# Two bursts of weighted sums per step instead of four, in a software-pipelined attention stage

**Profile.** The page is one execution under the profiler, slowest core; times in us unless marked ns, Lnnn a source line. Parts: engine busy times, 40 slices in busy tenths (PEclk is TensorE's granted clock), DMA queues, the critical chain, the costliest instruction groups (busy, mean ns, idle before and its releaser), DMA issues.

```text
span 1695.9 us, 48447 instructions
## 1 busy us (share of the span) xinstructions
PE 1478.4 (87%) x13174; PEld 1223.8 (72%) x13175; DVE 1297.5 (77%) x3778; ACT 1059.8 (62%) x2437; POOL 1143.3 (67%) x1640
## 2 busy tenths in 40 slices
PE   2999999999999749999479999999999974999980
PEld 1687778777777538888357777777777753999970
DVE  4789999999999745555267999999999965555544
ACT  3577777777777626666347777777777762555540
POOL 4357777777777747777535787787878774666660
PEclk9999999999999959999779999999999996999995
DMA  6111212121212033333122223222222212322219
GB/s 185 55 55 59 70 56 70 55 69 56 68 57 68 21 104 97 96 96 109 56 75 72 83 79 85 72 85 74 82 79 76 76 48 89 89 87 84 85 42 296
DMA packets 150457, 138.38 MB, mean 82 GB/s; under 512 B 23566, under 2 KB 139164, under 8 KB 150368
## 3 DMA queue, kind: packets, MB, share of 16 engines
q1 hardware_dynamic: 131808, 102.36, 21.8%
q0 software_dynamic: 17408, 33.87, 6.1%
q10 hardware_dynamic: 1152, 1.07, 0.2%
HBM read 46.58 MB, written 42.37 MB: 52 GB/s over the span
## 4 chain that ended last, share of the span: by engine, by line
PE 46%; DVE 21%; issue 15%; POOL 8%; DMA 4%; SPq 3%; ACT 2%; DVEq 1%; POOLq 0%; ACTq 0%
DVE neg_max L1114 8%; PE ps L832 7%; PE ps L967 6%; PE ps L846 6%; PE ps L807 6%; POOL back_dram L594 4%; PE ps L805 4%; PE ps L983 4%; SPq L397 2%; PE ps L975 2%; PE ps L896 2%; DVE m_pad L1149 2%; POOL rows_dram L543 1%; DMA probs<-back_dram 1%; DVE stats L1047 1%
## 5 line engine op out<-in xcount | busy, mean ns | idle before, releaser
L634 ACT ACTIVATE probs<-ps 128x512 f32<-128x512 f32 x768 | 453.6, 603 | 138.6 <-PE ps L832 129.2
L1114 DVE TENSOR_REDUCE neg_max<-ps 128x4 f32<-128x512 f32 x768 | 503.0, 680 | 20.2 <-PE ps L807 17.5
L807 PE MATMUL ps<-kz,q_stack 96*128 96x512 f32 x768 | 422.6, 554 | 0.0
L551 POOL TENSOR_SCALAR_AFFINE_SELECT probs<-probs 128x512 f32<-128x512 f32 x512 | 319.6, 640 | 146.0 <-ACT probs L634 140.3
L594 POOL DMA_INDIRECT back_dram<-probs x288 | 283.2, 983 | 159.2 <-issue 118.5
L832 PEld LDWEIGHTS ps<-q_stack,kz 128*128 128x128 f32 x2048 | 332.2, 191 | 54.0 <-ACT probs L634 11.5
L832 PE MATMUL ps<-q_stack,kz 128*128 128x256 f32 (+1 forms) x2048 | 358.2, 277 | 2.6 <-ACT probs L634 1.6
L543 POOL DMA_INDIRECT rows_dram<-x_row,row_at x256 | 261.8, 1023 | 50.9 <-issue 47.6
L846 PE MATMUL ps<-probs,v_pad 128*32 128x256 f32 (+1 forms) x4096 | 219.5, 332 | 3.3 <-POOL probs L551 3.3
L805 PE MATMUL ps<-mask_b,ident_b 128*128 128x512 bf16 x512 | 201.4, 393 | 14.1 <-DMA kz<-halves 7.7
L983 PE MATMUL ps<-w_down,probs 128*128 x1152 | 159.3, 281 | 6.1 <-ACT probs L724 4.6
(11 more groups left out here) (173 smaller groups left out, 3154.2 us busy)
## 6 DMA issues: line engine op xcount, KB each, us to landing
kz<-halves SPq DMA_DIRECT2D x768, 32.0 KB
q_stack<-halves SPq DMA_DIRECT2D x192, 128.0 KB
probs<-rows_dram SPq DMA_DIRECT2D x144, 130.0 KB
y_back<-back_dram SPq DMA_DIRECT2D x64, 128.0 KB
probs<-back_dram SPq DMA_DIRECT2D x16, 512.0 KB, 6.9
back_dram<-probs POOLq DMA_INDIRECT x288
rows_dram<-x_row,row_at POOLq DMA_INDIRECT x256, 2.4
out<-X SPq DMA_DIRECT2D x8, 512.0 KB, 6.1
```

The costliest lines, as they stand in the source:

```text
L551: nc.gpsimd.affine_select(out=view, in_=view, compare_op=ALU.is_ge, fill=0.0, base=0, pattern=[[0, SLOTS], [1, P]], channel_multiplier=-1) ...
L634: nc.scalar.activation(dst, ps[:, BT[u % 2], :].rearrange("p (c q) -> p c q", q=SEQ if kind < 2 else P), ACT.Exp, scale=SCALE)\
L807: nc.tensor.matmul(bank, q_stack[0:96, b.ring, g, qt * P:(qt + 1) * P], kz[0:96, b.ring, g * SLOTS:(g + 1) * SLOTS, kt * P:(kt + 1) * P], ...
L1114: nc.vector.tensor_reduce(neg_max[:, b.ring, kind, g * SLOTS:(g + 1) * SLOTS], ps[:, BS[u % 3], :].rearrange("p (c k) -> p c k", c=SLOTS), ...
```

**Starting point.**

- median of 3 runs: 1700.09 us (1699.32 to 1700.18)
- the profiled execution: 1697.62 us, span 1695.9 us
- TensorE matmuls (PE): 1478.4 us busy, 87%
- VectorE (DVE): 1297.5 us, 77%
- GpSimd (POOL): 1143.3 us, 67%
- ScalarE (ACT): 1059.8 us, 62%
- weighted sums, L846: x4096, 219.5 us busy
- transposed scores, L832: x2048, 358.2 us busy
- scores, L807: x768, 422.6 us busy

**Computes.**

```python
qkv = (encodings @ attn_W + attn_b).reshape(b, n, H, 3 * HS).transpose(0, 2, 1, 3)
q, k, v = jnp.split(qkv, 3, axis=-1)
scores = jnp.einsum('bhki,bhqi->bhkq', k, q) / math.sqrt(HS)
scores = jnp.where(mask, scores, jnp.float32(NEG_INF))
prob = jax.nn.softmax(scores, axis=2)
combined = jnp.einsum('bhkq,bhkl->bhql', prob, v)      # the weighted sums
out = combined.transpose(0, 2, 1, 3).reshape(b, n, d) @ out_W + out_b
x = x + out
# then x = x + experts(layernorm(x)), the best 2 of 8 experts for each token
```

**Change tried.** The bursts of groups 0 and 1 are both issued in slot 5, and those of groups 2 and 3 both in slot 11. Each still waits for its own group's probabilities, and each still signals `pv_ok`.

```diff
-                    if slot in (2, 5, 8, 11) and b3.exists:
-
-                        g = (slot - 2) // 3
+                    for g in ((0, 1), (2, 3))[slot // 6] if slot in (5, 11) and b3.exists else ():
+
                         after(pe, S["p_sel"], b3, 2 * GROUPS, 2 * g + 2, base)
                         if g == 0:
                             after(pe, S["v_ok"], b3, 1, 1, base)
```

**Estimate beforehand.** In the attention stages TensorE and VectorE together were taken to hold the kernel. A new wait of 29 us, less most of 9 us in layer 0 and perhaps 14 in layer 1, left +6: 1706 us, between 1690 and 1722.

**Effect.**

| | before | after |
|---|---|---|
| median | 1699.99 us (4 runs) | 1717.85 us (4 runs, 1717.6 to 1719.92) |
| the profiled execution | 1697.62 us, span 1695.9 us | 1719.92 us, span 1718.1 us |
| TensorE busy | 1478.4 us, 87% | 1480.6 us, 86% |

A forecast was written before the change was run, and what follows sets the result against it.

The forecast's parts named there:

- The new wait: Slot 8, both layers: without its burst, TensorE waits for ScalarE's copy of the maxima, 64 steps x 0.45 = 29 us.
- What comes back later: Later in each step TensorE waits less: most of 9 us back in layer 0, perhaps 14 in layer 1.
- its old waits: TensorE's idle time, 0.27 us a step in layer 0 (VectorE's last queries piece), 0.64 in layer 1 (normed tile, others).
- The way to the other side: 128 joined bursts save up to 26 us of tile-shape changes; half counting, wait mostly covered: 1690 us; faster, chance 0.27.

**Why the prediction was right, and which of its terms were off.**

**What set the outcome.** In slot 8 TensorE bridged ScalarE with the burst of weighted sums: behind the transposes of the maxima ScalarE copies them for 1.02 us, and in layer 0 it then has an exponential of 0.32 us and the exponentials of the scores in its queue. Without that burst TensorE reaches the next transposed scores early and waits. In layer 0 the scores of slot 11 start 3.46 us after the transposes in both kernels, so the 0.79 us of the burst are not won there, while the burst is still to be done in slot 11. With that one burst moved and the other left in slot 2, layer 0 took 529.9 us instead of 513.6; with both moved 529.2, so layer 0 holds 15.6 us of the loss and layer 1 only 2.5. A spare burst put into the empty place in slot 8 of the changed kernel cost 0.95 us in layer 0, and 20.8 us in the kernel before. That pair of runs shows directly that TensorE waits there in layer 0.

**The direction and the place: right.** The forecast was 1706 us, between 1690 and 1722, slower, because of a wait for ScalarE's copy. The kernel took 1717.85 us, and the wait for the copy appeared in every step of layer 0 between 100 and 500 us (7.9 us, 23 times, where there was none). The change in time was three times the forecast one, 17.9 us instead of 6.

**The new wait: right for the copy, and right in sum by luck.** The prediction took 0.45 us in each of 64 steps, 29 us, and looked at the copy alone. The copy did cost 0.44 us a step in layer 0 (the scores of slot 9 start 1.63 us after the transposes of the maxima; the 1.98 of the kernel before, less the burst's 0.79, would be 1.19) and about as much in layer 1. Behind it the queued exponentials hold the PSUM banks, which the prediction left out: by slot 11 the whole 0.79 us are gone in layer 0, and 0.52 in layer 1 (3.19 us without the burst, 3.46 less 0.79 = 2.67 if nothing waited). The joined burst in slot 11, which its sum left out too, gives 0.15 back. Up to the scores of slot 0 TensorE lost 0.64 us a step in layer 0 (6.30 us instead of 5.66) and 0.37 us in layer 1 (6.03), over 31 steps each 19.8 and 11.5 us, 31 in sum.

**What comes back later: the term that was mis-sized.** The prediction took 9 us back from layer 0 and 14 from layer 1, since TensorE would reach its old waits later. In layer 0, 19.8 us became 15.6, so 4.2 came back (3.5 with the burst of slot 8 moved alone). The old wait there is for the queries. It ends a chain that TensorE's own matmuls of slot 5 start, and from these to the transposes it was 3.36 us before and 3.26 after: the wait moved along with TensorE, and fell only from 6.5 to 4.1 us in 400. A wait of 3.1 us for VectorE's reductions appeared too, which neither move alone shows. In layer 1, 11.5 us became 2.5, so 9.0 came back. With the burst of slot 8 moved alone it was 14.4 there, as the prediction had it: layer 1 then took 503.1 us, 2.9 less than before. The sum with these numbers is 31.3 - 13.2 = 18.1 us, and the medians differ by 17.9. That they meet so closely is partly luck: the split is from one execution of each kernel, whose spans differ by 22.2 us.

**What was not seen at all: the burst of slot 2.** The prediction gave it no price. With the burst of slot 2 alone moved to slot 5, the kernel took 1713.29 us against 1700.29, and 11.8 us of that lie in layer 1. There the transposes of the normed tile wait for a chain over VectorE, GpSimd and ScalarE, which ends in ScalarE's copy of the values. The burst ahead of them had stood in a wait; behind them it is paid. It then matters when the chain ends. In layer 1, moves one at a time cost -2.9 us (slot 8) and 11.8 us (slot 2), and both together 2.5. The difference goes with one VectorE instruction in the chain (row_at, 128x4 elements): with slot 2 alone moved it takes 1.12 us, with both moved 0.58, from the same start, 4.71 us into the step. The variances behind it end at 7.35 and 6.94 us, the normed tile at 10.24 and 9.83, and the step takes 17.12 and 16.71. The spare burst in slot 8 brings the longer instruction back in layer 1 (1.12 us), and with it the same 7.35, 10.24 and 17.12. So most of the 11.8 us is not TensorE's missing bridge but this instruction; that is read from the traces, and no run changed it alone.

**The way to the other side.** The prediction gave up to 26 us to 128 joined bursts, 0.20 each. A pair takes 1.44 us instead of 1.58, so it is 0.14 each, 128 x 0.14 = 18 us of TensorE's time. In slot 11 it shortened the step, as the 0.15 us above. In slot 5 it did so in layer 1 (slot 3 to slot 5 grew by 0.66 us); in layer 0 the same stretch grew by 0.89, more than a whole burst. It could not outweigh the new waits: TensorE's busy time in the layer-0 stretch fell from 393.4 to 383.6 us of 400.

**What stays open.** How much of layer 0's larger loss is its small exponential. Moved out of ScalarE's queue there, it brought the scores of slot 11 forward by 0.26 us, but a slowed VectorE instruction took that back (1718.48 us against 1717.85), so its price was not measured alone. Nor is it shown why row_at is let through after one of GpSimd's two selects in layer 1 of the changed kernel and only after both with slot 2 alone moved, nor why the clock fell at the end of layer 0 in the profiled execution of the changed kernel.

**What to carry to other kernels.**

In a software-pipelined kernel a block of independent matmuls in front of a wait is a bridge, not only work. Before bursts are gathered, ask for each place that one leaves what TensorE does next and when its input is ready, and follow the other engine's queue up to the last instruction that holds a bank, not only the first wait. An old wait gives time back only if its input does not hang on TensorE's own earlier work. The prices of two such moves need not add up. A spare copy of the block in the place that it left tells within one run, stage by stage, whether TensorE is waiting there, as long as no instruction of another engine changes its length with it: that held in layer 0 here, and not in layer 1.

**What the runs showed of the hardware.**

- A VectorE instruction on 128x4 elements took 0.16 us where it started 0.09 us before a pair of GpSimd selects of 1.23 us, and 1.17 us, up to the end of the pair, where it started 0.06 us after. Started 0.09 us after, in layer 1, it ended with the first select in one kernel (0.59 us) and with the second in another (1.16). Moving one ScalarE instruction of 0.32 us was enough to tip it in most steps of layer 0 (a mean of 0.97 us over 22 of them). The Trainium skill, page "SBUF — State Buffer", section "Who interferes with whom", says that a VectorE instruction with two SBUF inputs contends with a GpSimd instruction that reads SBUF, and that issue order decides who blocks. The trace agrees: this one reads `pick_f` and `rank` from SBUF, the selects read `probs`, and in the rows above it is long only where a select started first.
- Two bursts of 32-column tiles in a row take 1.44 us, two apart 1.58. The Trainium skill, page "TensorEngine Tiling (Array Packing)", section "Key Properties", says that a change of tiling mode drains the engine. The 0.14 us saved where one burst follows another agree with that, without showing the drain itself.
